# Two of four mask pairs loaded as full rows, the other two spread by products after the opening fill; mixture 1's weights centred by a subtraction on GpSimd; fills and products in another order

## The edit

Mask pairs 2 and 3 come as a full 128-row transfer of 256 KB, third on the queue; pairs 0 and 1 are spread by products, fewer than before, behind an opening run of 16 products of ones in place of 13. VectorE takes the pairs in the order 2, 3, 0, 1, and the product that adds the image itself goes last. In mixture 1, an expert's weights less their first row are now computed by GpSimd as a difference of two tiles, the second of which is filled by a transfer of that one row to 64 partitions (512 KB written in all). Mixture 2's weights keep their products, in banks 4 and 5 and ahead of mixture 1's hidden products instead of among them. Some products of ones are taken out, others put in, and the order of several instructions is new.

```diff
@@ -21,6 +21,7 @@
 ROW = 32
+SPREAD = 2
 E, HID = 8, 256
@@ -94,9 +95,9 @@
         Xg = sb("Xg", [128, HW])
-        mask_rows = sb("mask_rows", [128, 2 * HW])
+        mask_rows, mask_full = sb("mask_rows", [128, HW]), sb("mask_full", [128, NJ - SPREAD, HW])
         packs = {p: sb("pack_" + p, [128, width(p)]) for p in PACKS if p != "mask"}
-        w1 = [sb("w1_2", [128, EP, HID]), sb("w1_3", [128, EP, HID])]
+        w1, w1_first = [sb("w1_2", [128, EP, HID]), sb("w1_3", [128, EP, HID])], sb("w1_first", [128, EP, HID])
         w2 = [sb("w2_2", [128, E, CH, C]), sb("w2_3", [128, E, CH, C])]
@@ -300,6 +301,8 @@
                     pe.wait_ge(m.hid, 4 * (k - 1) + 2 * step + 2)
+                elif step == 1:
+                    pe.wait_ge(s.w1[1], 2)
             for i in range(CH * part, CH * part + CH):
@@ -432,8 +435,6 @@
                 pe.wait_ge(g3.t, 1)
-            else:
-                pe.wait_ge(s.w1[1], 2)
             pe.transpose(a3_bank(A3_X, PX), xn3[:, h, :, :].rearrange("p d c -> p (d c)"), ident).then_inc(n.x3_ps, 1)
@@ -494,13 +495,13 @@
-        W1_BANKS = ((1, 7), (0, 0))
-
-        def w1_at(l, e):
-            return bank(W1_BANKS[l][e // 2])[:, HID * (e % 2):HID * (e % 2) + HID], e % 2 == 0
-
-        WARM = {"start": 13, "masks": 1, "variance": 2, "convolved": 1, "group": 4}
-        MASK_BANKS = (1, 2, 3, 5)
+        W1_BANKS = (4, 5)
+
+        def w1_at(e):
+            return bank(W1_BANKS[e // 2])[:, HID * (e % 2):HID * (e % 2) + HID], e % 2 == 0
+
+        WARM = {"start": 16, "group": 6}
+        MASK_BANKS, MASK_ORDER = (1, 2), (2, 3, 0, 1)
         FILLS = 15
@@ -509,16 +510,19 @@
             sp.dma_start(packs["conv"][:, :], a["conv"]).then_inc(load["conv"], 16)
+            sp.dma_start(mask_full[:, :, :], a["mask"].rearrange("p (j x) -> p j x", j=NJ)[:, SPREAD:, :]).then_inc(ld.mask_full, 16)
             sp.dma_start(packs["front"][:, :], a["front"]).then_inc(load["front"], 16)
...
             sp.dma_start(packs["attn2"][:, :], a["attn2"]).then_inc(load["attn2"], 16)
+            sp.dma_start(packs["late"][:, :], a["late"]).then_inc(load["late"], 16)
             for r in range(2):
...
                     .then_inc(ld.w1_2, 16)
-            sp.dma_start(packs["late"][:, :], a["late"]).then_inc(load["late"], 16)
+                sp.dma_start(w1_first[half_rows(r), :, :].rearrange("p e k -> p (e k)"),
+                             a["w1_2"][0:1, EP * HID * r:EP * HID * (r + 1)].to_broadcast([C, EP * HID])).then_inc(ld.w1_first, 16)
             for r in range(2):
@@ -598,6 +602,11 @@
                 ln_root(gp, 0, h)
+            gp.wait_ge(ld.w1_2, 32)
+            gp.wait_ge(ld.w1_first, 32)
+            for i in range(2):
+                part_of = slice(2 * i, 2 * i + 2)
+                gp.tensor_tensor(wc1[0][:, part_of, :], w1[0][:, part_of, :], w1_first[:, part_of, :], ALU.subtract).then_inc(s.w1[0], 1)
             ln_root(gp, 1, 0)
@@ -621,31 +630,27 @@
             pe.wait_ge(load["mask"], 16)
-            for j in range(NJ):
+            for j in range(SPREAD):
                 for r in range(2):
-                    last = pe.matmul(bank(MASK_BANKS[j])[half_rows(r), 0:HW], ones[ROW * j:ROW * j + 1, 0:C],
-                                     mask_rows[ROW * j:ROW * j + 1, HW * r:HW * r + HW], start=True, stop=True, tile_position=(ROW * j, C * r))
+                    at = C * r + ROW * j
+                    last = pe.matmul(bank(MASK_BANKS[j])[half_rows(r), 0:HW], ones[at:at + 1, 0:C], mask_rows[at:at + 1, :],
+                                     start=True, stop=True, tile_position=(at, C * r))
             last.then_inc(s.mask_ps, 1)
-            keep_warm(pe, 0, WARM["masks"])
-            pe.wait_ge(s.gn1_mv, 1)
-            keep_warm(pe, 0, WARM["variance"])
-
+            for i, j in enumerate(MASK_ORDER):
+                pe.wait_ge(s.conv_w, i + 1)
+                pe.wait_ge(s.xm, i + 1)
+                for h in range(HALF):
+                    pe.matmul(bank(4)[half_rows(h), 0:PX], conv_w[:, j, :], xm[:, j, PX * h:PX * h + PX],
+                              start=(i == 0), stop=False, skip_group_check=True)
             pe.wait_ge(load["front"], 16)
             for h in range(HALF):
-                pe.matmul(bank(4)[half_rows(h), 0:PX], fold[half_rows(h), :], Xg[half_rows(h), PX * h:PX * h + PX],
-                          start=True, stop=False, skip_group_check=True)
-            for j in range(NJ):
-                pe.wait_ge(s.conv_w, j + 1)
-                pe.wait_ge(s.xm, j + 1)
-                for h in range(HALF):
-                    last = pe.matmul(bank(4)[half_rows(h), 0:PX], conv_w[:, j, :], xm[:, j, PX * h:PX * h + PX],
-                                     start=False, stop=(j == NJ - 1), skip_group_check=True)
+                last = pe.matmul(bank(4)[half_rows(h), 0:PX], fold[half_rows(h), :], Xg[half_rows(h), PX * h:PX * h + PX],
+                                 start=False, stop=True, skip_group_check=True)
             last.then_inc(s.y_ps, 1)
...
                       start=True, stop=False, skip_group_check=True)
-            keep_warm(pe, 0, WARM["convolved"])
             pe.wait_ge(load["attn1v"], 16)
@@ -723,26 +728,16 @@
-            def first_weights(l, e):
-
-                to, start = w1_at(l, e)
-                if l == 0:
-                    pe.wait_ge(ld.w1_2, 32)
-                    pe.wait_ge(s.cent, 2)
-                    if e == 0:
-                        pe.wait_ge(s.b1T, 1)
-                    if e == 2:
-                        pe.wait_ge(s.wc, 1)
-                if l == 1 and e == 0:
-                    pe.wait_ge(ld.w1_3, 32)
-                    pe.wait_ge(s.turn_lng, 2)
-                    pe.wait_ge(b.ex, 3)
-                if l == 1 and e == 2:
-                    pe.wait_ge(s.w1[1], 1)
+            def first_weights(e):
+
+                to, start = w1_at(e)
+                pe.wait_ge(ld.w1_3, 32)
+                pe.wait_ge(s.turn_lng, 2)
+                pe.wait_ge(b.ex, 1)
                 for r in range(2):
-                    turn = less0[half_rows(r), :] if l == 0 else turn_lng[half_rows(r), e, :]
-                    last = pe.matmul(to[half_rows(r), :], turn, w1[l][half_rows(r), e, :], start=start, stop=True, skip_group_check=True)
-                last.then_inc(s.w1_ps[l], 1)
+                    turn = turn_lng[half_rows(r), e, :]
+                    last = pe.matmul(to[half_rows(r), :], turn, w1[1][half_rows(r), e, :], start=start, stop=True, skip_group_check=True)
+                last.then_inc(s.w1_ps, 1)
@@ -770,14 +765,15 @@
                 if g == 3:
-                    pe.wait_ge(s.w1[0], 2)
+                    pe.wait_ge(s.wc, 1)
                 causal_mask(by_par(bank(4 + g)[:, 0:HW]), mask_mn)
...
                 if h == 1:
-                    pe.wait_ge(s.w1[0], 1)
+                    pe.wait_ge(s.wg, 1)
+                    pe.wait_ge(s.b1T, 1)
                 pe.matmul(bank(h)[:, 0:QKV], rawT[half_rows(h), h, :], wc[half_rows(h), :], start=True, stop=True).then_inc(b.qkv_ps, 1)
@@ -846,25 +842,23 @@
             bias_products()
-            keep_warm(pe, 5, 1)
             first_v()
             first_scores()
+            keep_warm(pe, 0, 2)
             centred_weights()
+            keep_warm(pe, 0, 1)
             first_base()
-            first_weights(0, 0)
-            first_weights(0, 1)
             first_turned(0)
+            keep_warm(pe, 2, 1)
             first_turned(1)
-            first_weights(0, 2)
             first_values(0)
-            first_weights(0, 3)
             first_values(1)
...
             second_tokens(1)
+            mask_first(3)
             second_projected(0)
             second_projected(1)
-            mask_first(3)
             mask_first(1)
@@ -879,18 +873,20 @@
             turned_scores(1)
+            first_weights(0)
             projected(0)
-            valued(1, 0)
+            first_weights(1)
             pe.wait_ge(b.t, 1)
             pe.matmul(bank(PROJ_BANK)[:, 0:C], part("late", "wq3")[0:C, :], part("late", "wk3")[0:C, :], start=True, stop=True).then_inc(s.wqk3_ps, 1)
+            valued(1, 0)
             valued(1, 1)
+            first_weights(2)
+            first_weights(3)
             mix_turn(pe, 0)
-            first_weights(1, 0)
             mix_logits(pe, 0)
...
             mix_hidden(pe, 0, 1, 0)
-            first_weights(1, 1)
             projected(1)
@@ -901,30 +897,25 @@
             mix_hidden(pe, 1, 0, 0)
+            mix_hidden(pe, 1, 0, 1)
             mix_fold(pe, 0, 0)
             mix_fold(pe, 0, 1)
-            mix_hidden(pe, 1, 0, 1)
-            first_weights(1, 2)
-            first_weights(1, 3)
             mix_outputs(pe, 1, 0, 0)
             mix_hidden(pe, 1, 1, 0)
+            third_turn(pe, 0)
             mix_gates(pe, 1)
-            third_turn(pe, 0)
             mix_hidden(pe, 1, 1, 1)
...
             mix_outputs(pe, 1, 1, 1)
+            third_scores(pe, 0)
```

(46 more changed lines are left out.)

## What the kernel has to compute

```python
x = x + einsum('bchw,ocr,rhw->bohw', gn(x), mat1 * Alpha, mask)    # convolution; mask: (8, 16, 16)
x = x + attention1(gn(x))            # one head of 64 over 256 pixels, with biases and an output product
t = tokens(x)                        # (8, 256, 64)
t = t + attention2(ln(t))            # 8 query heads, 4 key heads of 8, rotary, causal
t = t + mixture1(ln(t))              # 8 experts 64 -> 256 -> 64, gelu, the best two of a router
t = t + attention3(ln(t))            # one head of 64, causal
t = t + mixture2(ln(t))              # as mixture 1, with a normalization's gain and shift per expert
```

## The kernel as it stood

| what | before |
|---|---|
| time, median of 3 runs | 72.88 us (72.78 to 72.88) |
| time of the profiled execution | 72.74 us |
| its span, slowest core | 70.9 us (cores 69.8 to 70.9) |
| granted TensorE clock, by core | 0.996 to 1.0 |
| TensorE busy (matmul) | 64.5 us, 91% |
| VectorE, ScalarE, GpSimd busy | 36.1, 31.2, 19.9 us |
| share of TensorE in the chain that ended last | 84% |
| products of ones (L235) | 29, 11.1 us |
| products that centre weights (L744), mixture 1 and mixture 2 | 2.4 us each |
| transfers | 3.32 MB, nearly all in the first 17.7 us |

### Its profile

How to read it: one execution, slowest core, us unless ns; L and a number is a source line. 1 busy time by engine, 2 the same in 40 slices (tenths; PEclk the granted TensorE clock), 3 DMA queues, 4 the chain that set the end, 5 groups by cost and what they waited for, 6 DMA issues and landing times.

```text
span 70.9 us, 1748 instructions; the slowest of 8 cores (69.8 to 70.9 us)
## 1 busy us (share of the span) xinstructions
PE 64.5 (91%) x675; PEld 41.9 (59%) x675; DVE 36.1 (51%) x127; ACT 31.2 (44%) x70; POOL 19.9 (28%) x61
## 2 busy tenths in 40 slices
PE   5999997999989997896999999999979999999950
PEld 2332562576545662554677786777634897788830
DVE  0210833440376279275598557636585774593340
ACT  0814002257443603628964534179201597537500
POOL 6667005750033000003006001490038306803000
PEclk9999999999999999999999999999999999999999
DMA  0959899983000000000000000000000000000000
GB/s 3 201 139 198 175 203 230 185 303 139 0 0 5 0 0 14 0 0 0 0 5 0 9 0 0 0 6 13 0 0 0 0 0 0 0 9 19 0 0 19
DMA packets 2244, 3.32 MB, mean 47 GB/s; under 512 B 724, under 2 KB 1724, under 8 KB 2236
## 3 DMA queue, kind: packets, MB, share of 16 engines
q1 hardware_dynamic: 2160, 3.20, 20.3%
q0 software_dynamic: 64, 0.01, 0.2%
q10 hardware_dynamic: 12, 0.01, 0.1%
HBM read 3.13 MB, written 0.07 MB: 45 GB/s over the span
## 4 chain that ended last, share of the span: by engine, by line
PE 84%; DVE 6%; ACT 3%; issue 2%; POOL 1%; DVEq 0%
PE PS L306 13%; PE PS L389 12%; PE PS L235 12%; PE PS L744 6%; PE PS L363 3%; PE PS L410 3%; ACT b_P L1039 3%; PE PS L834 3%; PE PS L825 3%; PE PS L660 2%; PE PS L641 2%; PE PS L759 2%; PE PS L798 2%; PE PS L487 1%; PE PS L277 1%
## 5 line engine op out<-in xcount | busy, mean ns | idle before, releaser
L246 POOL TENSOR_TENSOR ln_rstd<-ln_mv,nhalf 128x1 f32<-128x1 f32 x8 | 4.4, 551 | 27.0 <-DVE ln_mv L241 27.0
L235 PE MATMUL PS<-const-bfloat16-1.0 128*128 128x512 bf16 x29 | 11.1, 495 | 0.8 <-PEq L1374 0.8
L314 ACT ACTIVATE m_hid<-PS 128x512 f32<-128x512 f32 x16 | 8.8, 592 | 4.3 <-PE PS L306 4.3
L306 PE MATMUL PS<-m_xT,wc 64*128 64x128 f32 x128 | 10.5, 287 | 0.0
L389 PE MATMUL PS<-m_hid,w 128*64 128x128 f32 x128 | 9.2, 280 | 0.0
L306 PEld LDWEIGHTS PS<-m_xT,wc 64*128 64x128 f32 x128 | 8.6, 187 | 0.5 <-issue 0.3
L389 PEld LDWEIGHTS PS<-m_hid,w 128*64 128x64 f32 x128 | 6.8, 136 | 1.6 <-issue 1.1
L399 DVE SCALAR_TENSOR_TENSOR m_tmp<-PS,pack_late,m_gb 128x128 f32<-128x128 f32 x16 | 4.9, 346 | 5.5 <-ACT m_gb L368 3.1
L235 PEld LDWEIGHTS PS<-const-bfloat16-1.0 128*128 128x128 bf16 x29 | 3.4, 124 | 5.1 <-issue 4.5
L357 POOL COPY m_spread<-m_gate 128x512 f32<-128x512 f32 x4 | 2.4, 609 | 9.7 <-DVE m_gate L352 9.7
L1180 DVE TENSOR_REDUCE b_turned<-PS 128x8 f32<-128x1024 f32 (+1 forms) x2 | 3.5, 1761 | 1.8 <-PE PS L795 1.4
(11 more groups left out here) (198 smaller groups left out, 112.5 us busy)
## 6 DMA issues: line engine op xcount, KB each, us to landing
w<-in_w_dram SPq DMA_DIRECT2D x4, 256.0 KB, 6.5
w<-in_w_dram SPq DMA_DIRECT2D x2, 512.0 KB, 9.0
pack_attn<-in_attn_dram SPq DMA_DIRECT2D x1, 240.0 KB, 3.2
pack_late<-in_late_dram SPq DMA_DIRECT2D x1, 152.0 KB, 6.6
pack_conv<-in_conv_dram SPq DMA_DIRECT2D x1, 130.0 KB, 2.5
Xg<-in_x_dram SPq DMA_DIRECT2D x1, 128.0 KB, 2.2
pack_front<-in_front_dram SPq DMA_DIRECT2D x1, 97.5 KB, 3.2
pack_attn<-in_attn_dram SPq DMA_DIRECT2D x1, 97.5 KB, 3.3
```

The costliest lines, as they stand in the source:

```text
L235: pe.matmul(bank(at), one.to_broadcast([128, 128]), one.to_broadcast([128, 512]), start=True, stop=True, skip_group_check=True)
L246: gp.tensor_tensor(lrstd[:, i, h, 0:1], mv[:, i, h, 1:2], nhalf[:, 0:1], ALU.pow).then_inc(n.rstd[i], 1)
L306: last = pe.matmul(bank(HID_BANK + 2 * step + r)[:, PX * i:PX * i + PX], wc1[l][half_rows(r), e, 128 * c:128 * c + 128], xpT[half_rows(r), ...
L314: act.activation(hid[:, k, at:at + 2 * CH, :].rearrange("p i x -> p (i x)"), bank(HID_BANK + 2 * step + r), ACT.Gelu)\
```

## A guess before measuring

The prediction took TensorE to bound the kernel (84% of the chain that ended last) and summed gains of 0.6 + 0.85 - 0.15 + 0.3 = 1.6 us to 71.3 us, between 70.6 and 72.2 us 8 times in 10.

## On the chip

The edit cost 3.5% of the run time.

| | before | after |
|---|---|---|
| time, median of 4 executions | 72.86 us (72.78 to 72.88) | 75.52 us (74.75 to 75.81) |
| ratio to before | | 1.0351 (95% interval 1.0267 to 1.0434) |
| profiled execution, and its span | 72.74 us, 70.9 us | 75.81 us, 74.0 us |
| granted TensorE clock, by core | 0.996 to 1.0 | 0.950 to 0.954 |
| TensorE busy | 64.5 us, 91% | 65.8 us, 89% |

The account below looks back on a forecast made before the run.

Parts of the forecast that it names:

- The step that failed: GpSimd's subtraction for mixture 1: ready over 10 us before needed, so GpSimd's slower speed costs nothing directly.
- The way to the other side: Subtraction slows VectorE's rotary work, mask transfer lands late, clock falls: together over 1.8 us, 73.1 us; slower chance 0.08.
- First attention: Mixture 1's centring products, 2.2 us, leave the chain; four added fills and VectorE's first-half work limit the gain to 0.85.
- Start: Opening: two mask products run early, three more products of ones delay the rest, one fill goes; gain 0.6 us together.
- Mixture 1: Mixture 2's centring moves ahead of the hidden products: gain 1.01 us, loss about 1.15, net loss 0.15.
- third attention: Fill at 49.05 and three more leave the scores and probabilities' path; gain 0.3 us, limited by the mixture's last sums.

## Review

### Why the prediction was wrong

The main cause of the loss is TensorE's granted clock, which on the slowest core fell to one half (1.2 of 2.4 GHz) at 23.4 us and stayed there until 30.2. The scores of the second attention lie in that stretch: 7.39 us from the second half's transposes to the first exponential, 4.73 before, so 2.66 of the 3.1 us by which the span grew. With eight products of ones put into TensorE's idle places and nothing else changed, the clock stayed at 1.0 and the kernel took 73.2 to 73.4 us instead of 75.5, in the two of four executions in which no core's clock fell.

**What let it fall** has two parts, both from the change. The centring products of mixture 1, 2.2 us of TensorE work, left a stretch in which VectorE's chain of residual, moments and rotary work sets the pace. And GpSimd's subtraction, 2.5 us long, ran just beside VectorE's two additions of the rotary work, which went from 0.26 to 0.81 and 0.88 us, and TensorE waited for them. It was busy 3.98 of the 6.00 us before the fall; the same 6 us had 5.62 before the change. With the subtraction made to wait until the rotary work was done, the kernel took 72.13 us, 1% less than before the change, and in 9 of 11 executions no core fell. So the slowed additions were needed for the fall on all cores; whether they would have been enough without the missing products, no run shows. Of the 3.4 us between the two kernels, about 1.2 are the additions and the second transposes behind them, and the rest is the clock. The Trainium skill, "TensorE: Matmul & The Clock Gate", section "A second HAM failure mode: psum-queue depth-cycling", tells of a kernel in which frequent short idle times between groups of products brought the clock down and up again, between the levels one half and full only. The trace agrees: the longest wait of TensorE for another engine in that region was 0.80 us, and the granted clock went 1.00, 0.50, 1.00, once.

**What stays open** is why the clock of single cores fell now and then in the repaired kernels too (on one core in 2 of 11 executions with the subtraction moved, and in 2 of 4 with the products of ones) and never in 17 executions of the kernel before. In the one such case with a trace, the core that fell, in the kernel with the subtraction moved, and one that did not had been busy 5.45 and 5.46 of 6.00 us with the same work.

**The step that failed** is the sentence that GpSimd's subtraction would be ready long before mixture 1 needs it, "so that engine's slower speed costs nothing directly", and with it a sum that put the subtraction and the clock at nothing. It was ready at 23.3 us and needed at 38.9. But when it ran, and beside what, cost more than how long it took: 1.17 us in the rotary work, and its part in the 2.66 us of the clock. The Trainium skill, "GPSIMD Engine Reference", section "Key points", says that GpSimd shares its SBUF interfaces with VectorE and contends with VectorE instructions that have two SBUF inputs. The trace agrees in both directions: the addition of two SBUF tiles took three times as long (0.26 to 0.81 and 0.88), and the product with one input in PSUM stayed at 0.42. Both additions ended about 0.1 us after a subtraction of 1.27 us ended, so what they paid was the rest of the subtraction beside them.

**The way to the other side was named, and priced too low.** The prediction listed this contention, a late mask transfer and a falling clock, at over 1.8 us together and 73.1 us, and gave a slower kernel 8%. The two that struck cost 1.17 and 2.66. The trace of before allowed a better chance. The prediction counted 2.2 us of products taken out, four products of ones put in and 0.85 us of time back. But the four stand ahead of 17.4 us, and behind it two groups of centring products, at 18.08 and 19.25 us and 1.16 us together, went with nothing in their place, just ahead of 4.7 us of dense products. Of these, the 16 score products took 2.02 us at half clock, 1.07 before.

**First attention: right in size.** The forecast was 0.85 us from the centring products taken out, limited by VectorE's 0.85 for the first half; the stage shrank by 0.92 us, from 9.92 to 9.00.

**Start: 0.6 us forecast, 0.17 on the slowest core.** The forecast is more than its own terms: 0.8 from two mask products run early, less 0.76 for three more opening products, leaves almost nothing and not 0.3, and the product of ones taken out adds 0.32. Measured, from the spreading of the masks to the group moments the kernel gained 0.80 us (from 4.66, 6.40 to 11.06, to 3.86, 7.04 to 10.90), less than the 1.12 of those two terms. The three more opening products gave most of it back: they moved the spreading from 6.40 to 7.04 us, and from 5.91 to 6.35 us in the mean of the eight cores. The full rows of the masks came in between 4.73 and 7.05 us, depending on the core, on the slowest one just as the spreading began. Where the clock held they decided which core was slowest: with the eight products of ones they came at 7.23 us on that core, and TensorE stood idle for 1.02 us for them.

**Mixture 1 and third attention: the loss right, the gain too large.** Mixture 2's centring ahead of the hidden products cost 1.09 us (1.15 forecast). What it gave back where it had stood was to be 1.01 us, and the removed products of ones 0.3, so 1.31 together; the stretch from mixture 1's logits to mixture 2's, which holds both, shrank by 0.69, and the rest of the kernel by 0.04. The centring products had filled time in which TensorE would have waited:

```profile
47.22 0.66 PE L392 MATMUL PS<-m_hid,w 128*64 128x128 f32 x8 [0.33 <-DVE T L421]
...
48.98 0.33 PE L438 MATMUL PS<-pack_ident,xn 128*128 128x128 f32 x1 [0.46 <-DVE xn L431]
```

It now waits 0.33 us for VectorE's sums of the first half and 0.46 us for the third attention's normalized tokens, which VectorE and GpSimd make; before, it waited for neither. With the centring put back, on a kernel whose clock holds, the stages were 1.10 shorter and 0.89 longer and the time the same within about 0.1 us.

### What to carry to other kernels

Work taken off TensorE is a gain only if TensorE stays busy enough until the next dense stage: after such a change, read the busy share of TensorE and the granted clock in the microseconds ahead of that stage, before anything else. A background operation on GpSimd needs a start time as well as a deadline: hold it behind the VectorE instructions on the chain that read two SBUF tiles. Products of ones kept the clock here, but where the idle time can be removed instead, that is better: 72.1 us with the subtraction moved, 73.2 to 73.4 with the products of ones, 72.4 to 72.5 with both. None of the three rid the kernel of executions in which a single core fell.
